# A graph block's scan kernel: two of four heads weighed on ScalarE throughout, and the B matrix spread one scan step earlier on TensorE

## The chip, the cores and the metric

The kernel runs on one core of one Trainium2 chip. The metric is device time of one execution in microseconds (us); lower is better. The program's names for the engines are those of the profile: PE is TensorE, DVE is VectorE, ACT is ScalarE, POOL is GpSimd, SP is SyncE.

## What is computed

A graph of 6,250 nodes (256 features) and 200,000 edges sorted by target passes through two blocks. The first has a graph attention with four heads of 64 features, a selective scan (Mamba) over the nodes in order of their degree, and a gated feed-forward; the second is a graph convolution with batch norm. Cut to what the change touches:

```
w      = exp(leaky_relu(s_src[src] + s_tgt[tgt]) - bound)      per edge and head
agg    = segment_sum(proj[src] * w, tgt) / segment_sum(w, tgt)  attention
h_t    = exp(dt_t * A) * h_(t-1) + (dt_t * x_t) * B_t           scan over 6,250 rows,
y_t    = h_t . C_t                                              256 channels, 16 states
```

## The kernel before

`build` calls five blocks one after the other: `tables_block`, `local_block`, `nodes_block`, `gcn_pass` and `output_block`. The change lies in `local_block` alone. That block does two jobs at once, which share all engines.

**Edges.** They are cut into 196 superblocks of 1,024 edges (8 blocks of 128). For superblock s POOL gathers the source rows into `rows` (line 646, three slots). What follows is cut in three parts. In "score" DVE forms the scores from the gathered rows and PSUM (`scores`, lines 1118 to 1124) and a selection matrix (line 1110); ACT then takes the exponentials (`weights`, lines 902 and 903), prepares the other selection matrix for superblock s+2 (`select_rows`, lines 922 and 923) and weighs half of the edge blocks (`scale_rows`, line 911). In "weigh" DVE multiplies the rows of its heads by their weights in one instruction (`weigh`, line 1130), ACT weighs the other half of the blocks (line 911) and copies the sums of superblock s-1 out of PSUM (`copy_sums`, line 930), and PE does `exchange` (lines 719 to 728). In "sum" PE adds up the weighed rows with eight selection matmuls (`sums`, line 740; the profile lists 16 instructions, two for each), after it has waited for DVE's and ACT's weighing, and DVE adds an older superblock's sums to the total (line 1136).

Who weighs which head is set by `share(s)`: DVE weighs the first `share(s)` heads, ACT the rest, one instruction of 128x64 for each block and head. Up to superblock 48 it gives two heads to DVE; from 49 (`ALONE`) on it gives three to DVE and one to ACT.

**Scan.** The 6,250 rows are cut into 25 chunks of 250. For each chunk the 16 states are done one after the other, one in each unit (i, n), n = 0 to 15, in a pipeline of four stages over chunks: while chunk c is scanned, chunk c+1 has its gates made, chunk c+2 is projected and chunk c-1 leaves. For state n the steps are:

- PE spreads row n of B over all partitions into the PSUM bank `drive[n % 2]` (`spread_b`, line 774), and row n of C into `psC` (`spread_c`, line 780).
- DVE multiplies the drive by dt*x in place (`push`, line 1200).
- ACT copies the last state of the step before out of h (line 952) and makes the decay exp(dt*A) of the next step, two instructions (`decays`, line 954; two buffers).
- DVE runs the scan over both halves (line 1215) and multiplies h by C into `hc` (line 1251).
- PE adds `hc` into `psY` (`sum_state`, line 788).

DVE's order in unit n is scan n, push n+1, work of the chunk, hc n. PE's order in unit n is spread_b n+1, spread_c n, sum_state n-1, then projection matmuls of that unit (lines 813 to 864; the largest are the convolution's in unit 4, line 828). ACT's order is state copy and decays n+1, then its work for the unit: the tanh of the convolution in unit 5 (lines 982 to 987), the softplus in unit 9 (lines 1002 to 1008), smaller ones in others. `spread_b` for n waits until scan n-2 has read the bank; `spread_c` n waits for hc n-1.

**Order.** Each engine runs its instructions in the order that `order()` writes out: after the histogram and the ranking (superblocks 0 to 48), superblocks 49 to 51 run whole, and then the 448 units are mixed with the parts of the remaining superblocks, about one part after each unit. Three units thus carry one superblock, and since 16 is no multiple of three, its parts fall on other units in each chunk. Units 32 to 431 scan; they are called the scan stage here. No engine passes over an instruction that waits: what is behind it in its queue waits too.

Of the kernel before, what the change touches and what calls it, by code (L numbers as in the profile page):

```python
# [31 lines left out]
HEADS, HD = 4, 64  # L32
TP = 125
TILES = N // TP
# [10 lines left out]
DSTATE, DCONV, DTR = 16, 4, 16  # L45
CH = 250
CT = CH // TP
NCH = N // CH
# [232 lines left out]
def local_block(nc, A, S, K):  # L281
# [11 lines left out]
    HBLOCKS = HSTEPS // HPER  # L293
# [3 lines left out]
    PROJECT, GATES, SCAN, LEAVE = range(4)  # L297
# [1 line left out]
    BC = 32  # L299
    WEIGHED, JOINED = 2, 2  # L300

    ALONE = HBLOCKS + TILES // 2 + 4

    def share(s):

        return HEADS - 2 if s < ALONE else HEADS - 1

    def order():

# [49 lines left out]
    with ExitStack() as stack:  # L359
# [41 lines left out]
        with ExitStack() as early:  # L401
# [82 lines left out]
        dbc_done, part1_ready, rest1_ready, part2_ready, rest2_ready, parts_ready = sems(  # L484
            "dbc_done", "part1_ready", "rest1_ready", "part2_ready", "rest2_ready", "parts_ready")
        dt_done, dt_left, mag_ready, poly_ready, dt_ready, dtx_ready = sems(
            "dt_done", "dt_left", "mag_ready", "poly_ready", "dt_ready", "dtx_ready")
        decay_ready, b_done, c_done, bx_ready, scanned, hc_ready, y_summed = sems(
            "decay_ready", "b_done", "c_done", "bx_ready", "scanned", "hc_ready", "y_summed")
# [20 lines left out]
        def stages(i):  # L510
            return (lambda lag: 0 <= i - lag < NCH), i - PROJECT, i - GATES, i - SCAN, i - LEAVE

        with nc.Block() as block:
# [194 lines left out]
            def _(pe):  # L708
# [58 lines left out]
                                                start=False, stop=True, skip_group_check=True)  # L767
                    last.then_inc(strip_summed, 1)

                def spread_b(c, n, slot):  # L770

                    if c * DSTATE + n >= 2:
                        pe.wait_ge(scanned, c * DSTATE + n - 1)
                    nc.tensor.matmul(drive[n % 2], pick[:, n:n + 1].to_broadcast([128, 128]),  # L774
                                     parts[:, slot].unsqueeze(1).to_broadcast([128, 2, CH]), start=True, stop=True).then_inc(b_done, 1)

                def spread_c(c, n, slot):
                    if c * DSTATE + n >= 1:
                        pe.wait_ge(hc_ready, c * DSTATE + n)
                    nc.tensor.matmul(psC[:, 0:CH], pick[:, DSTATE + n:DSTATE + n + 1].to_broadcast([128, 128]),  # L780
                                     parts[:, slot], start=True, stop=True).then_inc(c_done, 1)

                def sum_state(c, n):
                    pe.wait_ge(hc_ready, c * DSTATE + n + 1)
                    if n == 0 and c >= 1:

                        pe.wait_ge(y_left, c)
                    nc.tensor.matmul(sumY, K.ident[:, :], hc[:, n % 2], start=(n == 0), stop=(n == DSTATE - 1)).then_inc(y_summed, 1)  # L788

                def unit(i, n):  # L790
                    on, a, b, c, e = stages(i)
                    u = i % 2
                    if n == 0 and on(LEAVE):
                        sum_state(e, DSTATE - 1)
                    if on(SCAN):
                        if n + 1 < DSTATE:
                            spread_b(c, n + 1, u)
                        spread_c(c, n, u)
                        if n:
                            sum_state(c, n - 1)  # L800
                    if n == 0 and on(PROJECT):
                        if a == 0:
                            pe.wait_ge(params_in, 16 * 12)
                            pe.wait_ge(init_ready, 2)
                        pe.wait_ge(x_in, (a + 1) * 16)

                        if i >= 2:
                            pe.wait_ge(z_left, i - 1)
                        elif i == 1:
                            pe.wait_ge(conv_left, 1)  # L810
                        for j in range(CT):
                            for k in range(2):
                                last = nc.tensor.transpose(proj[:, k, j * TP:(j + 1) * TP], xr[:, j, k * 128:(k + 1) * 128],
                                                           K.ident[0:TP, 0:TP])
                        last.then_inc(x_turned, 1)
                    if n in (1, 2) and on(PROJECT):
                        m = n - 1
                        if m == 0:
                            pe.wait_ge(xT_ready, a + 1)
                        for k in range(2):  # L820
                            last = nc.tensor.matmul(proj[:, m], in_w[:, k, m * 128:(m + 1) * 128], xT[:, u, k], start=(k == 0), stop=(k == 1))
                        if m == 1:
                            last.then_inc(main_done, 1)
                    if n == 4 and on(PROJECT):
                        pe.wait_ge(main_copied, a + 1)
                        for half in range(2):
                            for k in range(DCONV):
                                last = nc.tensor.matmul(proj[:, half], taps[:, half, k], xin[:, half, k:k + CH], start=(k == 0), stop=(k == DCONV - 1))
                        last.then_inc(conv_done, 1)
                    if n == 6 and on(GATES):  # L830
                        if on(PROJECT):
                            pe.wait_ge(conv_left, a + 1)
                        else:
                            pe.wait_ge(z_left, b)
                        pe.wait_ge(xc_ready, b + 1)
                        for k in range(2):
                            last = nc.tensor.matmul(proj[:, 0], x_w[:, k], xc[:, 1 - u, k], start=(k == 0), stop=(k == 1))
                        last.then_inc(dbc_done, 1)
                    if n == 8 and on(GATES):

                        pe.wait_ge(rest1_ready, b + 1)
                        for m in range(2):
                            last = nc.tensor.matmul(proj[:, m], dt_w[:, m * 128:(m + 1) * 128], dt_rows[:, :], start=True, stop=True)
                        last.then_inc(dt_done, 1)
                    if n == 10 and on(LEAVE):
                        if on(GATES):
                            pe.wait_ge(dt_left, b + 1)
                        else:
                            pe.wait_ge(z_left, NCH)
                        if e >= 1:  # L850
                            pe.wait_ge(out_copied, e)
                        pe.wait_ge(y_ready, e + 1)
                        for j in range(CT):
                            for k in range(2):
                                last = nc.tensor.matmul(psO[:, j], y[:, k, j * TP:(j + 1) * TP], out_w[:, k], start=(k == 0), stop=(k == 1))
                        last.then_inc(out_done, 1)
                    if n in (12, 13) and on(GATES):
                        m = n - 12
                        if m == 0:
                            pe.wait_ge(dt_left, b + 1)  # L860
                            if on(LEAVE):
                                pe.wait_ge(out_copied, e + 1)
                        for k in range(2):
                            last = nc.tensor.matmul(proj[:, m], in_w[:, k, (2 + m) * 128:(3 + m) * 128], xT[:, 1 - u, k], start=(k == 0), stop=(k == 1))
                        if m == 1:
                            last.then_inc(z_done, 1)
                    if n == DSTATE - 1 and on(GATES):
                        pe.wait_ge(parts_ready, b + 1)
                        spread_b(b, 0, 1 - u)

                def body():
                    for what, j, n in order():
# [1181 lines left out]
def build(nc, A, out):  # L2054
# [16 lines left out]
    with ExitStack() as stack:  # L2071
        P = Parts(nc, stack, "")
        K.ident = P.sb("ident", [128, 128])
        K.iota = P.sb("iota", [128, 128])
        K.pidx = P.sb("pidx", [128, 1])
        K.steps = P.sb("steps", [1, 132])
        K.low = P.sb("low", [128, NSB])
        K.smax = P.sb("smax", [EP, HEADS])
        K.rounds = P.sb("rounds", [1, 1], I32)
        K.rank = P.sb("rank", [TP, TILES], I32)  # L2080
        K.tgt = P.sb("tgt", [TP, TILES, HEADS])
        K.acc = P.sb("sums", [128, 3, NA])
        K.emax = P.sb("emax", [TP, 1])
        tables_block(nc, A, S, K)
        local_block(nc, A, S, K)
        nodes_block(nc, A, S, K)
        gcn_pass(nc, A, S, K)
        output_block(nc, A, S, K, out)
# [56 lines left out]
```

## Time and profile before

| | |
|---|---|
| median of three runs | 5811.98 us (5810.87 to 5812.82) |
| profiled execution | 5813.86 us, its span 5812.1 us |
| busy over the whole span | PE 58%, DVE 53%, ACT 30%, POOL 58% |

The page's strip of 40 equal slices (145.3 us each) shows the stages. DVE in tenths:

```profile
DVE  2776844999989989898588884000000000000015
```

The eights and nines of the eighth to the nineteenth slice (1017 to 2761 us) are the scan stage; the zeros are the second block's gather of edges, the last digits its batch norm. A matmul's end is modelled, so a busy PE is not a PE at its peak. "Idle before" and "waits" name who ended a wait, as far as semaphores tell.

### The profile page before, as it was taken

How to read it: one execution, taken by the hardware profiler on the slowest of the kernel's cores; microseconds unless marked ns; L12 is line 12 of the kernel's file. 1: busy time of each engine (PE TensorE's matmuls, PEld its weight loads, DVE VectorE, ACT ScalarE, POOL GpSimd, SP SyncE). 2: the span in 40 equal slices, each digit the busy share in tenths (PEclk: the TensorE clock that was granted, in tenths of full speed). 3: DMA queues.
4: the chain of work that ended last, by engine and by line, in shares of the span. 5: the costliest groups of instructions: out<-in, count | busy, mean ns of one | idle time of the engine just before them, and what ended most of it. 6: DMA issues, size and time to landing. Idle time of an engine off the chain costs nothing. (4 is left out here: it accounts for less than half of the span.)

```text
span 5812.1 us, 62070 instructions
## 1 busy us (share of the span) xinstructions
PE 3361.7 (58%) x18569; PEld 2099.4 (36%) x18569; DVE 3065.2 (53%) x6448; ACT 1731.8 (30%) x5389; POOL 3364.0 (58%) x3365
## 2 busy tenths in 40 slices
PE   4895846777777778777355554434433334333343
PEld 3774634444444444443244443222222222222222
DVE  2776844999989989898588884000000000000015
ACT  1443434666656656665122221000000000000012
POOL 1675777666656666666111102777777777777730
PEclk7665567888878888888688886666666666666676
DMA  4334454333333333334111111333333333333332
GB/s 135 94 96 118 130 140 124 99 101 104 103 92 101 103 99 104 100 99 106 45 36 36 36 35 58 104 102 103 102 103 102 103 102 103 103 103 102 103 91 71
DMA packets 296935, 551.43 MB, mean 95 GB/s; under 512 B 110762, under 2 KB 170264, under 8 KB 296141
## 3 DMA queue, kind: packets, MB, share of 16 engines
q0 software_dynamic: 163328, 427.37, 26.8%
q1 hardware_dynamic: 133288, 120.32, 7.6%
q8 instruction: 139, 2.28, 0.2%
q14 instruction: 180, 1.47, 0.1%
HBM read 508.33 MB, written 38.98 MB: 94 GB/s over the span
## 5 line engine op out<-in xcount | busy, mean ns | idle before, releaser
L646 POOL DMA_INDIRECT loc_rows<-proj_rows,loc_src x1568 | 1570.2, 1001 | 897.9 <-issue 557.0
L1353 POOL DMA_INDIRECT gcn_rows<-x_scaled_rows,gcn_src x1568 | 1526.5, 974 | 605.7 <-issue 605.4
L1389 PE MATMUL gcn_psA<-gcn_rows,gcn_sel 128*48 128x256 f32 x3136 | 681.5, 614 | 1236.3 <-issue 1197.1
L1440 DVE TENSOR_TENSOR sums<-sums,gcn_psT 128x96 f32 x196 | 50.0, 255 | 1846.8 <-PE gcn_psT L1376 1846.8
L1389 PEld LDWEIGHTS gcn_psA<-gcn_rows,gcn_sel 128*48 128x48 f32 x3136 | 333.0, 195 | 1477.6 <-issue 1477.6
L1407 ACT COPY gcn_part<-gcn_psA 112x256 f32<-112x256 f32 x196 | 72.9, 372 | 1959.5 <-PE gcn_psA L1389 1959.5
L740 PE MATMUL loc_psA<-loc_rows,loc_sel 128*48 128x261 f32 x3136 | 534.4, 498 | 128.9 <-ACT loc_part L930 125.7
L1215 DVE TENSOR_TENSOR_SCAN loc_h<-loc_decay,loc_state,loc_psB 128x250 f32<-128x250 f32 x800 | 542.4, 720 | 15.2 <-ACT loc_decay L954 7.6
L911 ACT ACTIVATE loc_rows<-loc_rows 128x64 f32<-128x64 f32 x1960 | 499.9, 334 | 0.5
L788 PE MATMUL loc_psY<-loc_hc,ident 128*128 128x500 f32 x800 | 478.6, 684 | 13.4 <-DVE loc_hc L1251 13.4
L740 PEld LDWEIGHTS loc_psA<-loc_rows,loc_sel 128*48 128x48 f32 x3136 | 248.9, 156 | 385.9 <-issue 263.3
L954 ACT ACTIVATE loc_decay<-loc_dt,loc_a_neg 128x250 f32<-128x250 f32 x800 | 357.4, 496 | 6.1 <-POOL loc_dt L672 6.1
L1597 POOL COPY node_rank<-rank 125x2 int32 (+1 forms) x25 | 10.1, 402 | 582.4 <-DVE node_pre L1795 544.4
L1130 DVE TENSOR_TENSOR loc_rows<-loc_rows,loc_psw 128x1536 f32<-128x1536 f32 (+1 forms) x196 | 316.7, 1616 | 19.9 <-ACT loc_rows L903 19.1
L902 ACT ACTIVATE loc_psw<-loc_expo 128x32 f32<-128x32 f32 x196 | 39.4, 201 | 963.1 <-DVE loc_expo L1120 963.1
L1200 DVE TENSOR_TENSOR loc_psB<-loc_psB,loc_dtx 128x500 f32<-128x500 f32 x400 | 266.9, 667 | 111.4 <-PE loc_psB L774 101.3
L780 PE MATMUL loc_psC<-loc_parts,loc_pick 128*128 128x250 bf16 x400 | 118.9, 297 | 291.6 <-DVE loc_hc L1251 290.9
L1251 DVE TENSOR_TENSOR loc_hc<-loc_h,loc_psC 128x500 f32<-128x500 f32 x400 | 267.0, 667 | 3.2
L780 PEld LDWEIGHTS loc_psC<-loc_parts,loc_pick 128*128 128x128 bf16 x400 | 39.8, 99 | 401.5 <-DVE loc_hc L1251 385.5
L1164 DVE TENSOR_SCALAR_CACHE_REDUCE loc_seen<-loc_keys,loc_keycol 125x6250 bf16<-125x6250 f32 (+49 forms) x50 | 176.4, 3527 | 9.7 <-DMA loc_keys<-keys 9.7
L774 PE MATMUL loc_psB<-loc_parts,loc_pick 128*128 128x500 bf16 x400 | 160.4, 401 | 27.9 <-DVE loc_h L1215 27.4
L746 PE MATMUL loc_psY<-loc_ohhi,loc_ohlo 125*128 125x49 bf16 x1600 | 167.9, 280 | 8.8 <-DVE loc_ohlo L1145 8.8
(260 smaller groups left out, 5875.1 us busy)
## 6 DMA issues: line engine op xcount, KB each, us to landing
loc_dstrow<-dst_sel_d SPq DMA_DIRECT2D x392, 96.0 KB
loc_rows<-proj_rows,loc_src POOLq DMA_INDIRECT x1568
gcn_rows<-x_scaled_rows,gcn_src POOLq DMA_INDIRECT x1568
proj_rows<-tab_rows SPq DMA_DIRECT2D x10, 634.8 KB
loc_tscore<-target_scores SPq DMA_DIRECT2D x392, 2.2 KB
tab_xt<-xT_d SPq DMA_DIRECT2D x10, 625.0 KB
loc_xrows<-x_d SPq DMA_DIRECT2D x10, 625.0 KB
loc_xr<-ordered_rows SPq DMA_DIRECT2D x25, 250.0 KB
```

The costliest lines, as they stand in the source:

```text
L646: pool.indirect_dma_start(rows[:, s % SLOTS, k, 0:ROW], None, S.proj, bass.IndirectOffsetOnAxis(ap=src[:, s * KB + k:s * KB + k + 1], axis ...
L740: last = nc.tensor.matmul(lane, sel[:, s % 4, k], rows[:, s % SLOTS, k], start=(k < 2), stop=(k >= KB - 2))
L788: nc.tensor.matmul(sumY, K.ident[:, :], hc[:, n % 2], start=(n == 0), stop=(n == DSTATE - 1)).then_inc(y_summed, 1)
L911: last = act.activation(there, there, ACT.Copy, scale=rows[:, s % SLOTS, k, D + head:D + head + 1])
L954: last = act.activation(decay[:, n % 2, half], dt[:, c % 2, half], ACT.Exp, scale=a_neg[:, half, n:n + 1])
L1130: v.tensor_tensor(there, there, psw[:, :, 0:heads].unsqueeze(3).to_broadcast([EP, KB, heads, HD]), ALU.mult).then_inc(weighed, 1)
L1164: link(v.tensor_scalar(seen[:, t % 2, first:], keys[:, first:], key, 0.0, ALU.is_lt, ALU.add, accum_out=smaller[:, t, 0:1]))
L1200: v.tensor_tensor(drive[n % 2], drive[n % 2], dtx[:, slot], ALU.mult).then_inc(bx_ready, 1)
L1215: last = v.tensor_tensor_scan(h[:, n % 2, half], decay[:, n % 2, half], drive[n % 2][:, half], state[:, half, n:n + 1], ALU.mult, ALU.add)
L1251: v.tensor_tensor(hc[:, n % 2], h[:, n % 2], psC[:, 0:CH].unsqueeze(1).to_broadcast([128, 2, CH]), ALU.mult).then_inc(hc_ready, 1)
L1353: pool.indirect_dma_start(rows[:, s % SLOTS, k, :], None, S.x1d, bass.IndirectOffsetOnAxis(ap=src[:, s * KB + k:s * KB + k + 1], axis=0)). ...
L1389: last = nc.tensor.matmul(lane, sel[:, s % 4, k], rows[:, s % SLOTS, k], start=(k < 2), stop=(k >= KB - 2))
```

## The change

`share(s)` gives two heads to DVE and two to ACT for every superblock, so from superblock 49 on DVE's instruction shrinks from 128x1536 to 128x1024, and ACT issues 16 instead of 8 weighing instructions for each superblock. On PE, `spread_b` runs one step further ahead: in unit n it is now spread_b n+2, and it stands behind spread_c n and sum_state n-1 instead of before them. Its wait on the bank is unchanged in meaning (the scan two steps earlier), which is now scan n itself. The first two of the first chunk are issued at the end of unit 15 of the turn before the scan stage. Nothing else changes.

```diff
@@ -299,11 +299,10 @@
     BC = 32
     WEIGHED, JOINED = 2, 2
 
-    ALONE = HBLOCKS + TILES // 2 + 4
 
     def share(s):
 
-        return HEADS - 2 if s < ALONE else HEADS - 1
+        return HEADS - 2
 
     def order():
 
@@ -767,10 +766,14 @@
                                                 start=False, stop=True, skip_group_check=True)
                     last.then_inc(strip_summed, 1)
 
-                def spread_b(c, n, slot):
-
-                    if c * DSTATE + n >= 2:
-                        pe.wait_ge(scanned, c * DSTATE + n - 1)
+                def spread_b(at):
+                    c, n = divmod(at, DSTATE)
+                    slot = c % 2
+                    if n == 0:
+                        pe.wait_ge(parts_ready, c + 1)
+                    if at >= 2:
+
+                        pe.wait_ge(scanned, at - 1)
                     nc.tensor.matmul(drive[n % 2], pick[:, n:n + 1].to_broadcast([128, 128]),
                                      parts[:, slot].unsqueeze(1).to_broadcast([128, 2, CH]), start=True, stop=True).then_inc(b_done, 1)
 
@@ -793,11 +796,11 @@
                     if n == 0 and on(LEAVE):
                         sum_state(e, DSTATE - 1)
                     if on(SCAN):
-                        if n + 1 < DSTATE:
-                            spread_b(c, n + 1, u)
                         spread_c(c, n, u)
                         if n:
                             sum_state(c, n - 1)
+                        if c * DSTATE + n + 2 < NCH * DSTATE:
+                            spread_b(c * DSTATE + n + 2)
                     if n == 0 and on(PROJECT):
                         if a == 0:
                             pe.wait_ge(params_in, 16 * 12)
@@ -864,9 +867,9 @@
                             last = nc.tensor.matmul(proj[:, m], in_w[:, k, (2 + m) * 128:(3 + m) * 128], xT[:, 1 - u, k], start=(k == 0), stop=(k == 1))
                         if m == 1:
                             last.then_inc(z_done, 1)
-                    if n == DSTATE - 1 and on(GATES):
-                        pe.wait_ge(parts_ready, b + 1)
-                        spread_b(b, 0, 1 - u)
+                    if n == DSTATE - 1 and on(GATES) and b == 0:
+                        spread_b(0)
+                        spread_b(1)
 
                 def body():
                     for what, j, n in order():
```

## Rows read from the trace of the kernel before

**Rows 1.** Busy time by engine over the scan stage.

```profile
core 0: us, PE busy (x) PEld busy (x) DVE busy (x) ACT busy (x) POOL busy (x), PEclk, DMA share, GB/s
986.00:2740.00 1754.00, 1359.78 (x7207) 738.09 (x7209) 1600.08 (x2778) 1068.87 (x3397) 1136.32 (x1137) 0.86 0.38 101
```

**Rows 2.** Waits of DVE in the scan stage: total us, times, longest.

```profile
DVE loc_psB L1200 <- PE loc_psB L774: 101.3, 61, 3.5
DVE loc_rest L1232 <- ACT loc_parts L992: 13.1, 8, 1.7
...
DVE loc_h L1215 <- ACT loc_decay L954: 7.6, 11, 0.9
```

**Rows 3.** Longest wait of ACT in the scan stage, same columns.

```profile
ACT loc_psw L902 <- DVE loc_expo L1120: 533.2, 129, 10.0
```

**Rows 4.** Groups by form, whole run: the two forms of the weighing on DVE.

```profile
L1130 DVE TENSOR_TENSOR loc_rows<-loc_rows,loc_psw 128x1536 f32<-128x1536 f32 x147 | 257.1, 1749 | 2.6 <-ACT loc_rows L903 2.5
...
L1130 DVE TENSOR_TENSOR loc_rows<-loc_rows,loc_psw 128x1024 f32<-128x1024 f32 x49 | 59.7, 1217 | 17.3 <-ACT loc_rows L903 16.6
```

**Rows 5.** Timeline of DVE, 1715 to 1724: start us, us, engine, line.

```profile
1715.89 1.75 DVE L1130 TENSOR_TENSOR loc_rows<-loc_rows,loc_psw 128x1536 f32<-128x1536 f32 x1
1717.56 1.36 DVE L1215 TENSOR_TENSOR_SCAN loc_h<-loc_decay,loc_state,loc_psB 128x250 f32<-128x250 f32 x2
1718.83 0.66 DVE L1200 TENSOR_TENSOR loc_psB<-loc_psB,loc_dtx 128x500 f32<-128x500 f32 x1
1719.40 0.67 DVE L1251 TENSOR_TENSOR loc_hc<-loc_h,loc_psC 128x500 f32<-128x500 f32 x1
1719.98 0.30 DVE L1136 TENSOR_TENSOR sums<-sums,loc_psX 128x144 f32 x1
1720.31 1.36 DVE L1215 TENSOR_TENSOR_SCAN loc_h<-loc_decay,loc_state,loc_psB 128x250 f32<-128x250 f32 x2
...
1722.74 0.18 DVE L1118 TENSOR_TENSOR loc_score<-loc_rows,loc_psX 128x32 f32<-128x32 f32 x1
...
1723.76 1.35 DVE L1215 TENSOR_TENSOR_SCAN loc_h<-loc_decay,loc_state,loc_psB 128x250 f32<-128x250 f32 x2
```

**Rows 6.** Timeline of ACT, 1723 to 1729, same columns.

```profile
1723.40 0.20 ACT L902 ACTIVATE loc_psw<-loc_expo 128x32 f32<-128x32 f32 x1 [2.29 <-DVE loc_expo L1120]
...
1724.93 1.05 ACT L911 ACTIVATE loc_rows<-loc_rows 128x64 f32<-128x64 f32 x4
1725.89 0.18 ACT L952 COPY loc_state<-loc_h 128x2 f32<-128x2 f32 x1
1725.97 0.89 ACT L954 ACTIVATE loc_decay<-loc_dt,loc_a_neg 128x250 f32<-128x250 f32 x2
...
1728.24 0.35 ACT L930 COPY loc_part<-loc_psA 112x261 f32<-112x261 f32 x1
1728.50 0.19 ACT L952 COPY loc_state<-loc_h 128x2 f32<-128x2 f32 x1
```

**Rows 7.** Timeline of ACT: work of units 5 and 9, same columns.

```profile
1718.07 0.80 ACT L982 ACTIVATE loc_tanh<-loc_psP,loc_conv_b 128x250 f32<-128x250 f32 x2
...
1720.14 0.18 ACT L952 COPY loc_state<-loc_h 128x2 f32<-128x2 f32 x1
...
1732.65 0.83 ACT L1002 ACTIVATE loc_mag<-loc_psP,loc_dt_b 128x250 f32<-128x250 f32 x2 [0.16 <-PE loc_psP L843]
...
1734.88 0.62 ACT L1008 ACTIVATE loc_series<-loc_mag 128x500 f32<-128x500 f32 x1
```

**Rows 8.** Timeline of PE, 1712 to 1736, same columns.

```profile
1712.98 3.54 PE L828 MATMUL loc_psP<-loc_xin,loc_taps 128*128 128x250 f32 x16
...
1718.57 1.97 PE L740 MATMUL loc_psA<-loc_rows,loc_sel 128*48 128x261 f32 x16
...
1728.59 0.39 PE L780 MATMUL loc_psC<-loc_parts,loc_pick 128*128 128x250 bf16 x1 [3.03 <-DVE loc_hc L1251]
...
1732.54 3.72 PE L740 MATMUL loc_psA<-loc_rows,loc_sel 128*48 128x261 f32 x16
```

**Rows 9.** Stretch 1729 to 1736, columns as in rows 1.

```profile
1729.00:1736.00 7.00, 7.00 (x22) 2.77 (x21) 5.19 (x8) 4.66 (x12) 1.59 (x2) 0.50 0.22 59
```

## Prediction

> **What bounds the kernel now.** I read the strip of 40 slices first, to see in which stretch the changed lines run, then the busy times of that stretch, then who waits for whom in it, and last the timelines of VectorE, ScalarE and TensorE side by side for some sixty microseconds in its middle. The scan stage lasts from 986 to 2740 us, 1754 us for 25 chunks or 400 units: 4.38 us for a unit. VectorE is busy for 1600 of them, 91%, ScalarE for 1069, 61% [rows 1]. The reader should see that VectorE is nearly full and that its idle time has one main cause: 101.3 us in 61 waits of the push on TensorE's spread of B [rows 2]. It hardly ever waits for ScalarE (7.6 us for decays, 13.1 us for a remainder). ScalarE on its side spends 533 us waiting for VectorE's scores, 4.1 us each time [rows 3]. So ScalarE has time to spare on average. Whether it has it at the right place is what decides here, since it makes the decay that VectorE's next scan but one wants, and makes it behind its weighing in the same queue.
>
> Stages outside the scan are left at nothing: superblocks 0 to 48 have two heads on ScalarE already, and in the seventeen others that run outside the stage (147 - 130, of which the sum below counts 130) the gathers on POOL set the pace and cover both VectorE's gain and ScalarE's extra work; without that cover, each would cost less than 2 us.
>
> **VectorE's part of the weighing.** The instruction took 1749 ns for three heads and 1217 ns for two [rows 4]: 0.53 us less, in 130 superblocks of the stage, 69 us if VectorE alone set the time.
>
> What the rows show, then, is an engine at 91% and another at 61%. The Trainium skill, Perfetto Trace Analysis, section "Identifying the Most-Contended Engine", says to find the engine with the highest occupancy and improve that one first. By that rule the sum would end with the 69 us, at 5743; by the rows that follow it doesn't, because what an engine is given also has a place in its queue.
>
> **ScalarE's part.** Four weighing instructions take 0.96 us from the first to what comes next (1724.93 to 1725.89) [rows 6]. There are now eight in each half: 0.96 us more in "score" and as much in "weigh", 1.92 us for a superblock, 250 us of ScalarE's time in all. To find what of it lies on the path I lay out a superblock that has no other work in it, counted from the end of hc in the unit that "score" follows.
>
> - VectorE [rows 5]: "score" to the next scan 1.02 us (1722.74 to 1723.76), a scan 1.27, push 0.57, hc 0.58, so 2.42 for the fixed steps; "weigh" 1.67, "sum" 0.33. Three units: 1.02 + 1.67 + 0.33 + 3 x 2.42 = 10.28 us before, 9.75 after if nothing waits.
> - ScalarE [rows 6]: it begins 0.66 us after that hc (1722.74 to 1723.40), reaches its weighing 1.53 later, weighs 0.96, and the state copy and two decays take 0.97: the decay for the scan after next is ready at 4.12. VectorE wants it at 1.02 + 2.42 + 1.67 = 5.11, so there is 0.99 us of slack before.
> - After: the decay is ready at 5.08, and VectorE wants it at 4.58. It waits 0.50. Then ScalarE weighs the other half (1.92), copies the sums (0.26, 1728.24 to 1728.50) and makes the next decay (0.97): 8.2. VectorE wants that one at 5.08 + 2.42 + 0.33 = 7.83 and waits 0.35 to 0.4.
> - Sum: 9.75 + 0.85 = 10.60 against 10.28. The gain of 0.53 is lost and 0.3 more.
>
> ScalarE's work for the chunk sharpens this. The tanh takes 2.07 us (1718.07 to 1720.14) and the softplus 2.85 (1732.65 to 1735.50) [rows 7], and where such work falls between a decay and the "weigh" half, the next decay is late by all of it; before, the first 1.6 us of it were covered. VectorE's own chunk work gives some time back in units 0, 11 and 12. I carried these steps through sixteen units for each of the three places at which the parts can start, TensorE left out. A chunk comes to 66.3, 64.4 and 65.7 us before (mean 65.5) and 67.9, 68.2 and 69.1 after (mean 68.4). As a check on the manner: 65.5 plus 101.3/25 = 4.05 for the push [rows 2] plus 0.5 for the running maximum makes 70.05, and the stage has 1754/25 = 70.2 [rows 1]. The largest new waits stand before scan 7 (2.5 us, tanh followed by "weigh"), scan 11 (3.0, softplus followed by "weigh"), the next chunk's scan 0 (2.2) and the first remainder in unit 7 (2.6, was 1.6). In one sum: VectorE's work -69 us, waits for ScalarE +143 us (5.7 a chunk), together +74.
>
> Bounds of this wait: nothing, if the 533 us of ScalarE's idle time [rows 3] took it all up, and 250 us, if every added instruction lay on the path. I take 143, because ScalarE's idle time lies ahead of the scores and the decay behind them.
>
> **The spread of B, one step earlier.** The number of matmuls is the same. The push no longer waits for what TensorE has behind it in the previous unit, and hc, which wants the spread of C, becomes the place where a late TensorE is felt: 0.57 us later [rows 5]. For 61 late pushes this is worth 61 x 0.57 = 35 us. What it costs: TensorE now waits in each unit until scan n has left its bank, and queued behind that wait are the projection and the edge matmuls, for which VectorE (hc, "score", "sum"), ScalarE (tanh, sums) and POOL's gathers wait. Where they are long, this shows: the convolution takes 3.54 us and the sums 1.97 [rows 8], and unit 4 has both, or the convolution and the exchange, in two chunks of three; about 0.9 us more each, 15 us. Bounds: 101 us gained, if no late push leaves anything behind, and a loss of the order of rival three. I take -35 + 15 = -20, nearest to the row that has the push, since most late pushes follow a chain (xT, cold matmuls) that stays.
>
> **Sum.** -69 + 143 - 20 = +54 us. The profiled execution took 5813.86 us, its span 5812.1 and 1.76 around it; 5813.9 + 54 = 5867.9. It stands 1.9 above the median of the runs, 5811.98, so against that median 5866.
>
> **Rivals.**
>
> 1. ScalarE's idle time takes up the added work, and VectorE keeps its gain. For it: 4.1 us of idle time before each score against 1.92 added, and only 11 waits for a decay now. Against it: the 0.99 us of slack in rows 5 and 6 is smaller than 0.96 + 0.53. It decides at the decay behind "score": if VectorE's scan starts later than ScalarE's second decay ends in most superblocks, this is the case. Time: -69, and up to 35 for the pushes, 5708 to 5743; faster. The Trainium skill, Perfetto Trace Analysis, section "Optimizing Scalar/DVE Operations", says that where VectorE is saturated, handing work to ScalarE may make sense; by that rule it would come out so. Chance 0.18.
> 2. The waits for ScalarE only fill the time that VectorE lost to late pushes: 74 less 74 of the 101. Time 5812, within 0.2%. For it: a later VectorE makes TensorE less late. Against it: the waits fall in other units, 2, 3, 9 for the pushes, 5, 7 and 11 for the decays. Here too the spread of B earlier does not do what it says, as its wait on the bank moves the lateness to hc. Chance 0.09.
> 3. TensorE becomes the bound. Its sums now wait for ScalarE's longer weighing, and after an idle stretch it runs at the lower clock: after 3.03 us of waiting for hc the same sixteen instructions took 3.72 us instead of 1.97 [rows 8], and the granted clock of that stretch is 0.50, the lower of its two levels, 1.2 GHz [rows 9]. If half of the 130 superblocks paid this 1.75, with some 0.6 of it covered, 65 x 1.15 = 75 us come on top: 5941. For it: new idle stretches in every unit; against it: most are shorter than 2 us, and the mean granted clock is 0.86. Chance 0.13.
>
> **How the numbers follow.** The forecast has 0.60. This kernel's measurement tells about 0.2% (11.6 us) from no change. Faster by more is rival one, 0.18; the same is rival two, 0.09; slower is the forecast and rival three, 0.73. The range for 8 in 10 reaches down to 5780, into the gap between rival one and no change, and up to 5930, most of the way to rival three; about one in ten lies beyond either end. The forecast's own range is 5825 to 5925.
>
> **What would show it.** In the scan stage after: the weighing on VectorE at 1217 ns; VectorE's wait for decays up from 7.6 us to over 100, most at scans 7 and 11 and after "score"; its wait at the push near nothing, with a new wait at hc of 60 to 90 us; ScalarE at three quarters busy and its wait for scores well below 533; the stage about 54 us longer and all else unmoved. It is wrong if the waits for decays stay below 69 us, or if the stage's gain or loss lies with TensorE.

## The result, and the profile after

The changed kernel takes 5890.35 us (median of four runs, 5887.94 to 5893.76) against 5811.42 for the kernel before beside it: 78.9 us more, ratio 1.014, 95% interval 1.0128 to 1.0152. The profiled execution's span is 5890.3 us, 78.2 more than before.

From the end of the first hc to the end of the last, the scan stage grew from 1750.6 to 1821.1 us, so 70.4 of the 78.2 us arose there. Busy time of that stretch, the kernel before and then the changed one (columns as in rows 1):

```profile
989.12:2739.76 1750.64, 1358.94 (x7204) 737.91 (x7206) 1596.82 (x2772) 1066.28 (x3388) 1133.66 (x1135) 0.86 0.38 101
```

```profile
989.76:2810.84 1821.08, 1397.35 (x7216) 744.80 (x7214) 1519.55 (x2772) 1311.36 (x4421) 1139.42 (x1134) 0.84 0.36 98
```

VectorE (third figure with a count) has 77 us less to do, ScalarE (fourth) 245 us more: 130 superblocks by 1.92 is 250. VectorE's own instruction shrank as the two forms of [rows 4] said; the 130 of the stage took 227.3 us together before:

```profile
L1133 DVE TENSOR_TENSOR loc_rows<-loc_rows,loc_psw 128x1024 f32<-128x1024 f32 x130 | 157.6, 1212 | 0.0
```

Its waits in the stage, to be held against [rows 2] (total us, times, longest):

```profile
DVE loc_hc L1254 <- issue: 113.8, 76, 3.3
DVE loc_h L1218 <- ACT loc_decay L957: 70.7, 60, 3.2
DVE loc_h L1218 <- issue: 33.7, 57, 3.3
DVE loc_rest L1235 <- ACT loc_parts L995: 32.8, 16, 2.7
DVE loc_y L1229 <- PE loc_psY L791: 15.9, 7, 3.0
...
DVE sums L1139 <- issue: 5.9, 9, 1.5
```

Line 1203, the push, is gone as a wait on TensorE; in its place stands hc (line 1254). "issue" there is not nothing: of the 76 such waits 75 ended within 0.25 us of the end of the spread of C (line 783). One of them, in the timeline of TensorE and of VectorE: the sums end late, the spread of C follows, hc starts after it.

```profile
1055.33 2.35 PE L739 MATMUL loc_psA<-loc_rows,loc_sel 128*48 128x261 f32 x16
1057.61 0.28 PE L783 MATMUL loc_psC<-loc_parts,loc_pick 128*128 128x250 bf16 x1
```

```profile
1057.99 0.68 DVE L1254 TENSOR_TENSOR loc_hc<-loc_h,loc_psC 128x500 f32<-128x500 f32 x1 [1.28 <-issue]
```

The waits before the scan (line 1218) are for ScalarE, under either name: each of the 57 under "issue" ended 0.09 us after the end of a decay. 50 of them are 0.49 to 0.52 us long; all 57 come to 33.7 us. One of the 50, in the timeline of all engines, with eight weighing instructions ahead of the decay (line 957) and the scan held until just after its end at 1052.08:

```profile
1049.20 2.00 ACT L914 ACTIVATE loc_rows<-loc_rows 128x64 f32<-128x64 f32 x8
...
1050.44 1.21 DVE L1133 TENSOR_TENSOR loc_rows<-loc_rows,loc_psw 128x1024 f32<-128x1024 f32 x1
...
1051.19 0.89 ACT L957 ACTIVATE loc_decay<-loc_dt,loc_a_neg 128x250 f32<-128x250 f32 x2
...
1052.17 1.36 DVE L1218 TENSOR_TENSOR_SCAN loc_h<-loc_decay,loc_state,loc_psB 128x250 f32<-128x250 f32 x2 [0.52 <-issue]
```

So VectorE's account of the stage is: 77 us less work; waits that ScalarE ends (decays 70.7 and 33.7, remainder 32.8) 137 us against 23 before, +114; waits that TensorE ends (hc, y, sums) 136 against 103 (the push 101.3, sums 2.0), +32. The sum is +69, and the stage shows +70.4. ScalarE's wait for scores fell less than its work grew:

```profile
ACT loc_psw L905 <- DVE loc_expo L1123: 428.8, 126, 9.7
```

On TensorE the new wait is where the diff put it: the spread of B (line 777) waits for the scan 230 times, 225.2 us, while the spread of C waits less for hc than before. TensorE's waits in the stage, before and then after:

```profile
PE loc_psC L780 <- DVE loc_hc L1251: 290.9, 202, 4.2
PE loc_psA L740 <- ACT loc_part L930: 41.2, 47, 2.2
```

```profile
PE loc_psB L777 <- DVE loc_h L1218: 225.2, 230, 2.3
PE loc_psC L783 <- DVE loc_hc L1254: 137.4, 88, 3.6
PE loc_psA L739 <- ACT loc_part L933: 42.4, 47, 2.0
```

The last row of each is TensorE's sums waiting behind ScalarE, a wait that the prediction's sum had no price for. What ends it is the copy of the superblock before out of PSUM (line 933), which stands behind the second half of the weighing in ScalarE's queue; the sums need both. It is as long as before, but not because nothing happened to it: with the earlier spread and ScalarE's work as before it falls to 1.1 us (ahead_only, below), and with ScalarE's added work and the old spread it rises to 166.8 (share_only). Some 8 us of the longer span lie outside the stage.

### The profile page after: what moved, and what is told of

Same layout as the page of the kernel before. It is cut to its first block and busy times, and to the rows that moved or that the text cites. A ratio compares the mean times of both kernels' runs of the same rounds, so it can differ in the third digit from the quotient of the medians.

```text
span 5890.3 us, 63246 instructions
## 1 busy us (share of the span) xinstructions
PE 3405.9 (58%) x18569; PEld 2111.6 (36%) x18569; DVE 2978.6 (51%) x6448; ACT 2011.0 (34%) x6565; POOL 3372.3 (57%) x3365
## 5 line engine op out<-in xcount | busy, mean ns | idle before, releaser
L914 ACT ACTIVATE loc_rows<-loc_rows 128x64 f32<-128x64 f32 x3136 | 780.7, 334 | 0.5
L739 PE MATMUL loc_psA<-loc_rows,loc_sel 128*48 128x261 f32 x3136 | 559.2, 517 | 146.6 <-ACT loc_part L933 142.0
L1218 DVE TENSOR_TENSOR_SCAN loc_h<-loc_decay,loc_state,loc_psB 128x250 f32<-128x250 f32 x800 | 542.5, 719 | 110.3 <-ACT loc_decay L957 70.7
L1254 DVE TENSOR_TENSOR loc_hc<-loc_h,loc_psC 128x500 f32<-128x500 f32 x400 | 267.3, 668 | 117.2 <-issue 113.8
L1133 DVE TENSOR_TENSOR loc_rows<-loc_rows,loc_psw 128x1024 f32<-128x1024 f32 x196 | 238.0, 1214 | 23.8 <-ACT loc_rows L906 23.0
L777 PEld LDWEIGHTS loc_psB<-loc_parts,loc_pick 128*128 128x128 bf16 x400 | 40.3, 101 | 511.1 <-DVE loc_h L1218 463.4
```

Of the source, the lines that this page charges most:

```text
L739: last = nc.tensor.matmul(lane, sel[:, s % 4, k], rows[:, s % SLOTS, k], start=(k < 2), stop=(k >= KB - 2))
L914: last = act.activation(there, there, ACT.Copy, scale=rows[:, s % SLOTS, k, D + head:D + head + 1])
L1133: v.tensor_tensor(there, there, psw[:, :, 0:heads].unsqueeze(3).to_broadcast([EP, KB, heads, HD]), ALU.mult).then_inc(weighed, 1)
L1218: last = v.tensor_tensor_scan(h[:, n % 2, half], decay[:, n % 2, half], drive[n % 2][:, half], state[:, half, n:n + 1], ALU.mult, ALU.add)
L1254: v.tensor_tensor(hc[:, n % 2], h[:, n % 2], psC[:, 0:CH].unsqueeze(1).to_broadcast([128, 2, CH]), ALU.mult).then_inc(hc_ready, 1)
```

## The experiments

**The two parts alone.** Theory A is the prediction's: ScalarE's weighing delays the decays. Rival B lays the loss to the earlier spread of B, rival C to both. share_only has the first hunk of the change and the old `spread_b`:

```diff
-        return HEADS - 2 if s < ALONE else HEADS - 1
+        return HEADS - 2
```

> Two heads on ScalarE throughout, the spread of B as before. Theory A (ScalarE's weighing stands in its queue ahead of the decays): +54 to +95 us against the kernel before, 5866 to 5906; VectorE's waits for decays and the first remainder 110 to 150 us, its waits at the push 60 to 100 us. Rival B (the earlier spread of B is what costs, through TensorE's new wait on the scan): -20 to -69 us, 5742 to 5791, waits for decays under 40 us. Rival C (each part costs some): +15 to +50 us.

Measured: 5944.02 us, 133 more than before, ratio 1.0227 (1.021 to 1.0244). This is beyond all three expectations, above A's on the side of A. The stage is 130 us longer (1880.5).

```profile
DVE loc_psB L1200 <- PE loc_psB L774: 174.5, 96, 3.9
DVE loc_h L1215 <- ACT loc_decay L954: 67.6, 64, 3.2
DVE loc_h L1215 <- issue: 33.1, 57, 3.3
DVE loc_rest L1232 <- ACT loc_parts L992: 32.5, 16, 2.7
```

```profile
PE loc_psA L740 <- ACT loc_part L930: 166.8, 71, 4.1
```

The waits for decays and the remainder come to 133 us, inside the range that A gave. What A did not foresee is the first row: the push waits for TensorE 174.5 us instead of 101.3. The row of TensorE says why: its sums (line 740) wait for ScalarE 166.8 us instead of 41.2, and the next spread of B stands behind them. Some of these waits also cost the clock. In TensorE's timeline, the sixteen instructions of the sums took 1.97 us after one idle stretch and 3.72 after another, the two lengths of [rows 8]:

```profile
1138.23 1.97 PE L740 MATMUL loc_psA<-loc_rows,loc_sel 128*48 128x261 f32 x16 [2.41 <-ACT loc_part L930]
...
1151.81 3.72 PE L740 MATMUL loc_psA<-loc_rows,loc_sel 128*48 128x261 f32 x16 [2.69 <-ACT loc_part L930]
```

The granted clock of the two (the third figure from the end) was 1.00 and 0.50, the upper and the lower of its levels, 2.4 and 1.2 GHz:

```profile
1138.23:1140.20 1.97, 1.97 (x17) 1.20 (x17) 1.94 (x3) 1.97 (x6) 1.80 (x2) 1.00 0.69 209
1151.81:1155.53 3.72, 3.72 (x17) 1.75 (x18) 1.85 (x4) 2.30 (x7) 0.78 (x1) 0.50 0.25 72
```

The length of the idle stretch alone does not tell which it will be: in the same stage the sums took 1.97 us after another stretch of 2.69, and 3.72 after three of 2.16.

ahead_only has the other hunks of the change, and `share` as before. The hunk that moves the spread:

```diff
                     if on(SCAN):
-                        if n + 1 < DSTATE:
-                            spread_b(c, n + 1, u)
                         spread_c(c, n, u)
                         if n:
                             sum_state(c, n - 1)
+                        if c * DSTATE + n + 2 < NCH * DSTATE:
+                            spread_b(c * DSTATE + n + 2)
```

> Three heads on VectorE from superblock 49 on as before, the spread of B one step earlier. Theory A: -35 to 0 us against the kernel before; VectorE's waits at the push near nothing and waits at hc of 60 to 100 us in their place. Rival B: +60 to +100 us, waits at hc of 160 us and more. Rival C: +10 to +50 us, waits at hc of 110 to 150 us, most in unit 5, behind the convolution.

Measured: 5818.49 us (ten runs, 5810.5 to 5830.22), 8 us more than before, ratio 1.0014 (1.0005 to 1.0024). It meets none of the three time ranges. The total of its waits at hc is that of rival C, but not their place, since most were to stand in unit 5.

```profile
DVE loc_hc L1256 <- issue: 110.8, 65, 4.3
```

So 101 us at the push became 111 at hc. Grouped by unit, those of unit 5, behind the convolution, rose from 13.0 us in 9 waits to 30.0 in 21. Where the 8 us arise is not shown: the traced execution was the fastest of the ten, and its stage is 1.6 us shorter than the stage before. The parts do not add: +133 and +8 against +79 for both. Beside two heads on ScalarE, the earlier spread is worth 54 us; by itself it costs some 8.

**ScalarE's queue put in order.** If the place of the weighing in ScalarE's queue is what costs, and not its amount, moving it behind the next decay must bring VectorE's gain out. late_share has two heads on ScalarE throughout, as share_only; ScalarE's first half goes to "weigh" and its second to "sum", from superblock 52 on, and TensorE's sums, which need both, to the next superblock's "score":

```diff
+    def late(s):
+        return HBLOCKS + TILES // 2 + 7 <= s < NSB
...
+                        elif what == "score" and late(j - 1):
+                            sums(j - 1)
                         elif what == "weigh":
+                            if j == NSB:
+                                sums(j - 1)
                             exchange(j)
-                        elif what == "sum" and j < NSB:
+                        elif what == "sum" and j < NSB and not late(j):
...
-                            scale_rows(j, range(HALF))
+                            if not late(j):
+                                scale_rows(j, range(HALF))
...
-                                scale_rows(j, range(HALF, KB))
+                                scale_rows(j, range(HALF) if late(j) else range(HALF, KB))
...
+                        elif what == "sum" and late(j):
+                            scale_rows(j, range(HALF, KB))
```

> Two heads on ScalarE throughout, the spread of B as before, and from superblock 52 on ScalarE weighs the first half of the blocks in 'weigh' and the second in 'sum', with TensorE's sums moved to the next superblock's 'score'. By theory A the decays then stand ahead of the weighing: the decay behind 'score' is ready at 3.2 us and wanted at 4.6, so VectorE's waits for decays fall under 30 us and the time to 0 to 69 us below the kernel before (5742 to 5811), at least 60 us below share_only. By rival B and C, or if the amount of ScalarE's work and not its place decides, it stays within 20 us of share_only.

Measured: 5742.1 us, ratio 0.9878 (0.9862 to 0.9895): 69 us faster than before, 202 faster than share_only with the same instructions.

```profile
DVE loc_psB L1211 <- PE loc_psB L778: 69.9, 48, 3.5
DVE loc_rest L1243 <- ACT loc_parts L1000: 15.4, 20, 1.5
DVE loc_h L1226 <- issue: 7.7, 8, 2.0
...
DVE loc_h L1226 <- ACT loc_decay L962: 1.4, 1, 1.4
```

ScalarE's timeline shows the order: the decay (line 962) now directly follows the selection, at 2.5 us after ScalarE's start on the scores (1100.49 to 1102.99), and the weighing (line 919) comes behind it.

```profile
1100.49 0.20 ACT L910 ACTIVATE loc_psw<-loc_expo 128x32 f32<-128x32 f32 x1 [4.34 <-DVE loc_expo L1131]
...
1102.10 0.89 ACT L962 ACTIVATE loc_decay<-loc_dt,loc_a_neg 128x250 f32<-128x250 f32 x2
1102.90 2.00 ACT L919 ACTIVATE loc_rows<-loc_rows 128x64 f32<-128x64 f32 x8
```

late_before is the control, the same diff with `share` as before.

> Control: the same later weighing and sums with one head on ScalarE as before, the spread of B as before. Theory A: VectorE waits for few decays before, so only some 10 to 20 us are to be had from decays and the remainder, and TensorE's sums move: -25 to +15 us against the kernel before. If the later sums by themselves were the gain in late_share, this one would gain as much.

Measured: 5770.54 us, ratio 0.9928 (0.9912 to 0.9945), 40 us faster, beyond the gain expected. So more than half of late_share's gain over the kernel before needs no second head on ScalarE; it comes out of waits that the old order had already, the push's above all (101.3 us then):

```profile
DVE loc_psB L1211 <- PE loc_psB L778: 65.2, 47, 2.9
DVE loc_rest L1243 <- ACT loc_parts L1000: 5.5, 8, 0.8
```

The second head then brings 28 of the 69 us (5770.5 to 5742.1). Of VectorE's time in the stage 61 us of work went (1607.0 to 1545.9 busy), and some 30 us came back as waits: 10 more at the remainder, 5 at the push, 9 at the scan, 4 at the sums and 4 for POOL.

**Two costs in share_only.** After these runs the theory was D: two waits, one of VectorE for decays, one of TensorE's sums for ScalarE's second half, each behind ScalarE's longer weighing. sums_late moves TensorE's sums alone (the second part of the diff above, on share_only), weigh_late ScalarE's weighing alone (the rest of it).

> share_only with TensorE's sums alone moved to the next superblock's 'score'; ScalarE's order unchanged. Theory D (two separate costs: decays behind the weighing on ScalarE, and TensorE's sums waiting for ScalarE's second half ahead of the next spread of B): TensorE's wait for ScalarE's weighing falls from 167 to under 40 us, VectorE's waits at the push from 174 to 60 to 110 us, its waits for decays and the remainder stay at 110 to 150 us; 5820 to 5875. If the late pushes come from TensorE's own work or clock and not from that wait, it stays within 20 us of share_only.

Measured: 5835.89 us, ratio 1.0041 (1.0027 to 1.0055), 108 us faster than share_only. The wait of TensorE's sums for ScalarE is no longer among TensorE's seven longest in the stage.

```profile
DVE loc_psB L1208 <- PE loc_psB L778: 93.9, 61, 3.9
DVE loc_h L1223 <- ACT loc_decay L962: 34.3, 48, 2.1
DVE loc_rest L1240 <- ACT loc_parts L1000: 32.7, 16, 2.7
DVE loc_h L1223 <- issue: 22.7, 42, 1.0
```

The push is back at 93.9 us, as D wanted. The waits for ScalarE fell too, from 133 to 90 us, where D said that they would stay. 25 of the 43 us went before scans 7 and 11, behind the tanh and the softplus (42.9 to 18.3 us), for which ScalarE needs matmuls of TensorE; that a less late TensorE brought them earlier is likely, but not shown. From here to late_share ScalarE's order alone changes: 94 us more (5835.89 to 5742.1), and the waits for decays go from 57 to 9. This is the cleanest test of theory A.

> share_only with ScalarE's weighing alone moved one part later ('weigh' and 'sum'); TensorE's sums stay in 'sum'. Theory D: VectorE's waits for decays fall under 30 us, but TensorE waits longer for the weighing, 200 us and more, and VectorE waits at the push 170 to 260 us; 5810 to 5900. If the decays were the whole cost of share_only, this one would be at 5742 to 5790 like late_share.

Measured: 6048.19 us, ratio 1.0412 (1.0394 to 1.043), 104 us slower than share_only and beyond D's range, on D's side.

```profile
DVE loc_psB L1207 <- PE loc_psB L778: 373.3, 122, 6.7
DVE loc_hc L1258 <- issue: 39.1, 8, 5.3
DVE loc_h L1222 <- ACT loc_decay L958: 11.2, 19, 1.4
```

```profile
PE loc_psA L744 <- ACT loc_rows L915: 296.7, 70, 6.8
```

The waits for decays are nearly gone (11.2 us), but TensorE waits 297 us for ScalarE, and the push behind it 373: the sums' place in TensorE's queue is shown to be a cost of its own. That the place in ScalarE's queue makes the decays late is shown by late_share against sums_late, since here a VectorE that is later anyway would hide some of it.

**What the earlier spread of B does, then.** sums_after is the changed kernel with TensorE's sums moved, late_after is late_share with the earlier spread.

> The changed kernel with TensorE's sums alone moved to the next superblock's 'score'. Theory D with part of it covered by the earlier spread: TensorE's wait for ScalarE's sums falls from 51 us to under 15, VectorE's waits that TensorE ends (hc, y, sums; 140 us) fall to 80 to 110 us, its waits for decays stay at 95 to 115 and for the remainder near 33; 5835 to 5870. If the earlier spread had already taken the sums off the path, and the waits at hc came from its own wait on the scan, it stays within 12 us of 5890.

Measured: 5838.48 us, ratio 1.0042 (1.0027 to 1.0056), 52 us faster than the changed kernel, and no different from sums_late without the earlier spread (5835.89). The time is in D's range; the waits that TensorE ends (76 us) are a little below theirs, and those for decays (70 us) well below the 95 to 115 expected, as in sums_late.

```profile
DVE loc_hc L1262 <- issue: 70.6, 50, 3.6
DVE loc_h L1226 <- ACT loc_decay L965: 40.2, 54, 1.6
DVE loc_rest L1243 <- ACT loc_parts L1003: 32.4, 16, 2.7
DVE loc_h L1226 <- issue: 29.6, 51, 1.4
```

> late_share with the spread of B one step earlier. Theory D: with TensorE's sums no longer waiting, the earlier spread has nothing left to cover; its own new wait costs as in ahead_only: -5 to +20 us against late_share, 5737 to 5762. If the earlier spread is worth what it was beside share_only (54 us), 5688 to 5700.

Measured: 5748.17 us, ratio 0.9891 (0.9874 to 0.9907); late_share has 0.9878 (0.9862 to 0.9895). The two intervals overlap. Waits at hc of 53.6 us stand for 69.9 at the push, and no time is won by it. Against sums_after, where ScalarE's order alone differs, late_after is 90 us faster. So in the changed kernel too both places count: 52 us for the sums on TensorE, then 90 for the weighing on ScalarE.

So in these runs the earlier spread pays for one thing alone: it takes the drive out from behind sums that wait long for ScalarE (166.8 us in share_only). With the 41.2 us of the kernel before, or with none, it is worth nothing or costs a little.

**More of it.** late_one gives ScalarE three of four heads in late_share's order.

```diff
-        return HEADS - 2
+        return HEADS - 3 if HBLOCKS + TILES // 2 + 7 <= s else HEADS - 2
```

> late_share with three heads on ScalarE and one on VectorE from superblock 52 on. VectorE's instruction gets about 0.53 us shorter once more, 69 us in 130 superblocks; ScalarE gets 250 us more and is over 85% busy. By the same laying out, four more weighing instructions in each of 'weigh' and 'sum' make the decay behind 'weigh' ready at 7.3 us against 6.8 wanted: waits for decays back at 60 to 150 us, 5730 to 5830. If ScalarE's place in the queue no longer matters, 5673 to 5700.

Measured: 5822.9 us, ratio 1.0025 (1.0015 to 1.0034), 81 us slower than late_share. The decays are late again, and the push with them; TensorE's sums wait 124.2 us in the stage.

```profile
DVE loc_psB L1211 <- PE loc_psB L778: 118.9, 74, 4.1
DVE loc_h L1226 <- issue: 42.4, 28, 3.9
DVE loc_rest L1243 <- ACT loc_parts L1000: 38.0, 23, 2.5
DVE loc_h L1226 <- ACT loc_decay L962: 29.5, 37, 2.0
```

The best of these kernels is late_share, 1.2% faster than the kernel before and 2.5% (5742.1 to 5890.35) faster than the changed one.

## Why the prediction was right

The direction and the stage were right, and so was the main mechanism, ScalarE's longer weighing ahead of the decays; 5890 lies in the range, and in the forecast's own. The size, 54 us against 79, came out closer than its terms. In VectorE's account the waits for ScalarE were 29 us below the forecast and those for TensorE 52 above it, VectorE's work fell by 8 more, and 8 us arose outside the stage. That the two large errors half cancel is luck.

The prediction was to be wrong if the loss lay with TensorE. In part it does: TensorE ended 32 of the 146 us of new waits, but moving its sums alone takes 52 of the 79 us back (sums_after).

- **VectorE's weighing, -69 us.** Right: 1212 ns against 1748 in the stage, 69.7 us in 130 instructions. VectorE's whole busy time fell by 77; the last section has one more cause.
- **Waits for ScalarE, +143 us.** Measured +114. Most single waits were right to within 0.1 us. VectorE was to wait 0.50 us for the decay behind "score", and 50 waits of 0.49 to 0.52 stand in the trace; the second wait of the plain superblock, 0.35 to 0.4, shows as 0.42 to 0.45 in most waits behind "sum" before scans 4, 10 and 15. Before scan 11, behind the softplus, seven waits come to 21.3 us, 3.0 each as worked out; before scan 7, behind the tanh, six of nine are 2.52 (2.5 worked out). Before scan 0 they are 1.5 instead of 2.2. What the trace has less of is waits: 61 of the 130 scans behind "weigh" waited, and 58 of those behind "sum". The layout left TensorE out; that a VectorE held up by TensorE finds its decay made is a likely reason, but it was not counted. late_share against sums_late shows the cause: with the weighing behind the decay these waits go.
- **The earlier spread of B, -20 us.** This is the term that failed. Waits that TensorE ends rose by 32 us instead, and the wait at hc was 113.8 where 60 to 90 were expected. Of its two halves, the cost behind the convolution was about right (15 us forecast; in ahead_only unit 5 lost 17 more). The relief of 61 x 0.57 = 35 us was not there: in ahead_only the waits moved from the push to hc at full length. And the sum left out a wait that it had named in rival three only: TensorE's sums need ScalarE's second half, which the change makes 1.92 us later. sums_late prices the sums' place at 108 us beside the old spread, sums_after at 52 beside the new one. Not all of that is new, since the sums waited 41.2 us in the kernel before; moving them alone there was not tried. Beside two heads on ScalarE the earlier spread thus gained 54 us, more than forecast, by covering a cost that was not in the forecast.
- **Outside the stage, nothing.** Measured 8 us. 4.4 of them lie in the rest of the block behind the scan (46.6 us before, 51.0 after; 53.1 in share_only), where superblocks still run, so the cover by the gathers was probably not whole. The others lie mostly in blocks that the change leaves alone, and in share_only those took less instead (2 us in all outside its stage).
- **Rival one** needed the decays on time. ScalarE still idled 429 us before scores and VectorE waited all the same. The Trainium skill, Perfetto Trace Analysis, section "Optimizing Scalar/DVE Operations", says that handing some work to ScalarE may make sense where VectorE is saturated. In the order of the change the runs speak against it (share_only +133 us); in late_share's order they agree, with 28 us gained of the 69.
- **Rival two** fell: the new waits came on top of the late pushes and even made them later.
- **Rival three** had the right place, sums behind ScalarE's weighing, but not the right cost: 33 sums of the stage took over 3 us, against 21 before, so twelve more and not 65. The mean granted clock of the stage went from 0.86 to 0.84.

## What to carry to other kernels

Before work is moved to an engine that idles, look at what stands behind it in that engine's queue and when the other engines want that; the share of idle time does not show it. Then follow the result of the moved work as well: here the consumer's place in TensorE's queue cost 108 us (share_only to sums_late), and the place in ScalarE's queue 94 more (sums_late to late_share). When both were put in order, the same instructions took 202 us less than in share_only, and the same order without the move was worth 40 us by itself.

## What was not expected of the hardware

VectorE's multiplication of y by the gate took 1219 ns on the mean in the stage before and 679 after (24 times each), with operands of the same form; in late_share it took 679, and in share_only 1329. This accounts for 13 of the 77 us of busy time. The trace shows what goes with it: in the kernel before, nine of the 24 ran beside POOL's own multiplication of the next gate (line 679) and took 1.87 to 2.20 us, the other fifteen did not and took 0.68. In the changed kernel none ran beside it; in share_only nine did and took 2.39 to 2.42. One of the nine of the kernel before:

```profile
1131.92 2.20 DVE L1229 TENSOR_TENSOR loc_y<-loc_y,loc_zs 128x500 f32<-128x500 f32 x1
1132.33 1.24 POOL L679 TENSOR_TENSOR loc_zs<-loc_tz,loc_z 128x500 f32<-128x500 f32 x1
```

So a change of order on one engine also changed where two others meet. No run was made to separate these two instructions by themselves.
